# First attention: both halves of x in one queue, contexts first in the other, values ahead of the queries, maxima one step ahead of the sums

### What does this kernel compute?

```python
q = (Q @ W_q).reshape(B, Sq, NUM_HEADS, D_K).transpose(0, 2, 1, 3)
k = K @ W_k
v = V @ W_v
scores = jnp.einsum('bhqd,bkd->bhqk', q, k) / jnp.sqrt(jnp.float32(D_K))
causal = jnp.tril(jnp.ones((Sq, Sk), dtype=bool))
scores = jnp.where(causal[None, None], scores, NEG_INF)
attn = jax.nn.softmax(scores, axis=-1)
out = jnp.einsum('bhqk,bkd->bhqd', attn, v)
out = out.transpose(0, 2, 1, 3).reshape(B, Sq, NUM_HEADS * D_V)
return out @ W_o
...
x = x + _L0_xattn_ref(_layernorm(x, axis=-1), ctx_1024, ctx_1024, ...)
x = x + _L0_ffn_ref(_layernorm(x, axis=-1), ...)
x = x + _L1_xattn_ref(_layernorm(x, axis=-1), ctx_1024, ...)
x = x + _L1_ffn_ref(_layernorm(x, axis=-1), ...)
```

### Which lines change?

Both halves of x go through SyncE's queue; ScalarE's queue begins with the contexts. The constants hold the causal mask once instead of twice, and it is copied twice on the chip. There are 24 rounds of products of ones instead of 34. The values of both batches are made before the first queries and copied before the second part of the query weights is rounded. VectorE finds the maxima of unit s+1 between the two sums of unit s. GpSimd splits and lays out the values one unit later than before.

```diff
@@ prologue: sync, tensor, scalar, vector
-            sp.dma_start(st.x[:, 0, :, :], d["x"][0]).then_inc(st.x_in[0], 16)
+            for b in range(B):
+                sp.dma_start(st.x[:, b, :, :], d["x"][b]).then_inc(st.x_in[b], 16)
...
-            for _ in range(34):
+            for _ in range(24):
...
-            act.dma_start(st.x[:, 1, :, :], d["x"][1]).then_inc(st.x_in[1], 16)
             act.dma_start(ctx_in[:, :, :], d["ctx"].rearrange("p (c k) -> p c k", c=DC)).then_inc(ctx_read, 16)
...
-            for f in range(B):
-                ln.statistics(dve, f, 0, st.x_in[f], 16)
+            ln.statistics(dve, 0, 0, st.x_in[0], 16)
             dve.wait_ge(ctxT_hi, 1)
             nc.vector.tensor_tensor(st.ctxT[1][:, :, :], ctx_in[:, :, :], fp32_of(st.ctxT[0][:, :, :]), ALU.subtract).then_inc(ctxT_lo, 1)
+            ln.statistics(dve, 1, 0, st.x_in[1], 16)
@@ attention0: tensor
-            values(0)
+            for b in range(B):
+                values(b)
             queries(0)
-            values(1)
@@ attention0: scalar
+            act.wait_ge(st.val0_psum, B)
+            nc.scalar.copy(val[0:SK, :, :], o_bank[0:SK, 0:B * dk].rearrange("p (b n) -> p b n", b=B)).then_inc(st.val0_done, 1)
             round_wq(1)
             scale_queries(0)
-            act.wait_ge(st.val0_psum, B)
-            nc.scalar.copy(val[0:SK, :, :], o_bank[0:SK, 0:B * dk].rearrange("p (b n) -> p b n", b=B)).then_inc(st.val0_done, 1)
@@ attention0: vector
-            nc.vector.tensor_copy(causal16[:, :], causal_raw[:, :]).then_inc(c_ready, 1)
+            for b in range(B):
+                last = nc.vector.tensor_copy(causal16[:, b * SK:(b + 1) * SK], causal_raw[:, :])
+            last.then_inc(c_ready, 1)
             split_wq(1)
             nc.vector.memset(zero16[:, :], 0.0)
+            for h in range(HEADS):
+                find_maxima(0, h)
             for s in range(STEPS):
-                if here(s):
-                    for h in range(HEADS):
-                        find_maxima(s, h)
                 if here(s - LAG_T):
                     split_probs(s - LAG_T)
                 if ends_group(s - LAG_T):
                     split_tails((s - LAG_T) // GROUP)
                 if here(s):
+                    add_up(HEADS * s)
+                    invert(HEADS * s)
+                if here(s + 1):
                     for h in range(HEADS):
-                        add_up(HEADS * s + h)
-                        invert(HEADS * s + h)
+                        find_maxima(s + 1, h)
+                if here(s):
+                    add_up(HEADS * s + 1)
+                    invert(HEADS * s + 1)
@@ attention0: gpsimd
-                if t < B:
-                    split_values(t)
-                if t == B:
+                if 0 < t <= B:
+                    split_values(t - 1)
+                if t == B + 1:
                     for b in range(B):
                         lay_out_main(b)
-                if B < t <= 2 * B:
-                    lay_out_tail(t - B - 1)
+                if B + 1 < t <= 2 * B + 1:
+                    lay_out_tail(t - B - 2)
@@ build, constants
-        st.consts = m.sb("consts", [P, P + PAIR + 2 + H + H // DC])
+        st.consts = m.sb("consts", [P, P + SK + 2 + H + H // DC])
```

More of the change, by code:

```diff
@@ L1960, in build @@
         st.mu = m.split("mu", [P, DC, ES])
-        st.consts = m.sb("consts", [P, P + PAIR + 2 + H + H // DC])
-        st.ident, st.causal_raw = st.consts[:, 0:P], st.consts[:, P:P + PAIR]
+        st.consts = m.sb("consts", [P, P + SK + 2 + H + H // DC])
+        st.ident, st.causal_raw = st.consts[:, 0:P], st.consts[:, P:P + SK]
         st.minus_half = m.sb("minus_half", [P, NC])
-        at = P + PAIR
+        at = P + SK
         st.head_mask0, st.tail_mask, st.head_mask1 = st.consts[:, at:at + 2], st.consts[:, at + 2:at + 2 + H], st.consts[:, at + 2 + H:]
@@ L2012, in constants @@
     return {
-        "consts": np.concatenate([np.eye(P), causal, causal, row // DK0 == np.arange(P // DK0), row // TAIL == np.arange(H) % 8,
+        "consts": np.concatenate([np.eye(P), causal, row // DK0 == np.arange(P // DK0), row // TAIL == np.arange(H) % 8,
                                   row // DK1 == np.arange(H // DC)], 1).astype(np.float32),
```

### Where does the old version spend its time?

How to read it: one execution, slowest core, us unless ns; L and a number is a source line. 1 busy time by engine, 2 the same in 40 slices (tenths; PEclk the granted TensorE clock), 3 DMA queues, 4 the chain that set the end, 5 groups by cost and what they waited for, 6 DMA issues and landing times.

```text
span 162.6 us, 3448 instructions; the slowest of 8 cores (159.3 to 162.6 us)
## 1 busy us (share of the span) xinstructions
PE 147.5 (91%) x1224; PEld 132.1 (81%) x1224; DVE 110.9 (68%) x270; ACT 94.5 (58%) x282; POOL 81.0 (50%) x142
## 2 busy tenths in 40 slices
PE   7966989999899999999999999889989998799790
PEld 7966867778789999999899999677978897678270
DVE  0419567888896918878833764989996687674640
ACT  3025368899875659224947464989993343774400
POOL 1400633999949092131599797498966045000000
PEclk9999999999999999999999999999999999999999
DMA  5896001770100340001370000996310000000012
GB/s 154 137 293 241 2 8 19 193 206 2 32 4 0 104 158 0 0 26 23 71 198 21 0 2 2 205 236 120 63 26 4 0 0 0 2 4 0 2 63 70
DMA packets 12001, 10.94 MB, mean 67 GB/s; under 512 B 5752, under 2 KB 10408, under 8 KB 11856
## 3 DMA queue, kind: packets, MB, share of 16 engines
q1 hardware_dynamic: 11408, 10.01, 23.8%
q10 hardware_dynamic: 576, 0.71, 1.6%
HBM read 9.42 MB, written 0.52 MB: 61 GB/s over the span
## 4 chain that ended last, share of the span: by engine, by line
PE 60%; DVE 14%; ACT 8%; DMA 6%; POOL 6%; issue 4%; ACTq 1%; DVEq 0%; POOLq 0%
PE att_p_bank L507 7%; PE ffn_o_bank L1775 7%; DMA early_w_raw<-in_wkv 6%; PE ffn_h_bank L1755 5%; PE att_q_bank L430 4%; PE att_s_bank L908 3%; ACT att_ex L574 2%; PE att_t_bank L462 2%; PE att_s_bank L449 2%; PE att_o_bank L1385 2%; POOL att_prob L1556 2%; DVE att_rsum L1473 2%; PE att_o_bank L490 2%; PE att_p_bank L449 1%; PE att_o_bank L492 1%
## 5 line engine op out<-in xcount | busy, mean ns | idle before, releaser
L1423 ACT ACTIVATE att_ex<-att_s_bank,att_mx 128x77 f32<-128x77 f32 x64 | 16.1, 384 | 2.4 <-DVE att_mx L1468 2.3
L762 POOL TENSOR_TENSOR att_prob<-att_ex,att_rinv 128x256 f32<-128x256 f32 x16 | 10.3, 641 | 6.7 <-DVE att_rinv L662 6.6
L1556 POOL TENSOR_TENSOR att_prob<-att_ex,att_rinv 128x256 f32<-128x256 f32 x16 | 9.9, 618 | 4.3 <-DVE att_rinv L1483 4.3
L236 POOL TENSOR_SCALAR all_var_eps<-all_mean_var 128x2 f32<-128x2 f32 x8 | 1.9, 241 | 19.9 <-DVE all_mean_var L231 19.7
L151 PE MATMUL pro_spare_ps<-all_ones 128*128 128x128 f32 x68 | 10.0, 320 | 1.0 <-POOL all_ones L140 1.0
L151 PEld LDWEIGHTS pro_spare_ps<-all_ones 128*128 128x128 f32 x68 | 9.8, 235 | 1.0 <-POOL all_ones L140 1.0
L656 DVE TENSOR_REDUCE att_rsum<-att_ex 128x4 f32<-128x308 f32 x16 | 7.6, 474 | 3.4 <-ACT att_ex L574 3.2
L507 PE MATMUL att_p_bank<-att_wo_hi,att_oT_hi 128*128 128x256 f32 x32 | 9.5, 296 | 0.0
L1755 PE MATMUL ffn_h_bank<-all_xT_hi,ffn_w_w_hi 128*128 128x256 f32 x32 | 9.3, 291 | 0.0
L1775 PE MATMUL ffn_o_bank<-ffn_w_w_hi,ffn_hT_hi 128*128 128x256 f32 x32 | 9.1, 284 | 0.2 <-DVE all_mu_unit L1869 0.2
L507 PE MATMUL att_p_bank<-att_wo_lo,att_oT_hi 128*128 128x256 f32 x32 | 9.0, 283 | 0.0
(11 more groups left out here) (371 smaller groups left out, 569.8 us busy)
## 6 DMA issues: line engine op xcount, KB each, us to landing
all_raw<-in_L_ffn_w SPq DMA_DIRECT2D x3, 1024.0 KB, 6.7
all_raw<-in_wq SPq DMA_DIRECT2D x4, 256.0 KB, 10.2
all_raw<-in_wo SPq DMA_DIRECT2D x1, 1024.0 KB, 12.3
all_raw<-in_L_ffn_w SPq DMA_DIRECT2D x2, 512.0 KB
all_xn<-in_L_xattn_w_kv SPq DMA_DIRECT2D x1, 512.0 KB, 3.9
out<-moe_y SPq DMA_DIRECT2D x4, 128.0 KB, 1.9
all_val_tail<-all_val SPq DMA_DIRECT2D x8, 52.0 KB
all_x<-in_x ACTq DMA_DIRECT2D x1, 256.0 KB, 3.7
```

What stands on the lines that cost most here:

```text
L762: nc.gpsimd.tensor_tensor(main, e[:, :, 0:MAIN], w.to_broadcast([P, B * NC, MAIN]), ALU.mult).then_inc(p_ready, 1)
L1423: last = nc.scalar.activation(ex[n % RING][:, r, :], s_bank[n % BANKS][:, r * SK:(r + 1) * SK], ACT.Exp, bias=mx[n % BANKS][:, r:r + 1], * ...
L1556: nc.gpsimd.tensor_tensor(main, e[:, :, 0:MAIN].rearrange("p (i h) k -> p i h k", i=2), w.to_broadcast([P, 4, MAIN]).rearrange("p (i h) k ...
```

### How long did it take before?

| | |
|---|---|
| time, median of 2 runs | 164.65 us (163.02 and 166.29) |
| the profiled execution, its own time | 164.62 us |
| its span on the slowest core (core 1), and range of the cores | 162.6 us, 159.3 to 162.6 |
| granted TensorE clock | 1.0 of full speed on every core |
| busy: TensorE, VectorE, ScalarE, GpSimd | 147.5, 110.9, 94.5, 81.0 us |
| chain that ended last | TensorE 60%, VectorE 14%, ScalarE 8%, DMA 6%, GpSimd 6% |
| TensorE busy in 0 to 10, 10 to 14, 14 to 18 us | 9.02, 2.10, 3.32 us |

### What was expected?

The prediction took the kernel to be bound by TensorE where the change acts, with TensorE waiting for loads ahead of that. Its terms, -4.0 - 0.7 + 3.3 = -1.4 us, gave 163.3 us, range 161.0 to 165.6.

### Did it help?

Run time went up by 1.6%.

The changed kernel took 167.07 us in the median of 11 runs (166.27 to 168.24), the kernel before 164.74 us of 10 (163.02 to 166.29). The ratio is 1.0162, 95% interval 1.0122 to 1.0201: slower by 1.6%. The ratio is taken from the means of the executions in the faster of two states, so it is not quite the quotient of the medians.

A forecast was written before the change was run, and what follows sets the result against it.

The forecast's parts named there:

- The layouts: First value product: last tail layout, now behind unit 5's weighting, ends at 45.2 us, 3.3 us later; TensorE idle some 4 us.
- What stands behind the wait: After the layout wait: all is TensorE work, so little of the 3.3 us comes back; no other cost was charged.
- The earlier start: Prologue: with x out of their queue, contexts land near 4 us, weights near 7, constants near 9.5; transposes start 4 us sooner.
- The maxima one step ahead: First steps: the earlier maxima save ScalarE a wait of about 0.7 us.
- The way named for a slower end: Loads limited by what all queues share, weights only 1 us sooner; with the layout's 3.3 us about 166.5 us; no own chance.

### Why was the prediction wrong?

Forecast were 163.3 us, 161.0 to 165.6, slightly faster; measured were 167.07 us against 164.74, slower by 1.6%. The main cause is that the values are laid out one unit later on GpSimd. With that alone put back the changed kernel took 161.35 us (ratio 0.9865 instead of 1.0162), and with that alone added the kernel before became 3.2% slower. It costs twice: TensorE waits 4.0 us for the last layout, and the granted clock, at 1.00 throughout in the profile before, falls to 0.50 in or behind that gap on every core. That is 1.2 GHz instead of 2.4, for some 3 to 10 us.

- **The layouts: mechanism and size right.** The forecast derived that the last tail layout, put behind the weighting of unit 5, and with it behind the maxima of unit 6, would end 3.3 us later and hold TensorE some 4 us. The wait was 4.0 us on each core, where it had been 0.6 to 0.7. From the first scores to the first value product it became 25.45 us instead of 22.55, 2.9 us more, with the small gain of the early maxima in it.

- **What stands behind the wait: the step that failed.** The forecast charged the wait at its own length, since "all behind it is TensorE work": it took that work to run at its old rate. It ran at half rate until the clock came back. With the wait filled by 32 transposes that nothing reads, so that the value product came no sooner, the clock stayed at 1.00 and the kernel was level with the one before (163.82 us, ratio 1.0032 instead of 1.0162). Without the fall of the clock the time lies inside the range of 161.0 to 165.6; with it, it does not. The trace of the kernel before could not answer the question, but could have raised it: on the core shown no wait of TensorE was longer than 1.9 us and the clock never moved, so nothing there said what a gap of 4 us does. The Trainium skill, page "TensorE: Matmul & The Clock Gate", section "Part 1: The HAM clock gate", says that the throttled state is the default and that activity releases it; the trace agrees, on core 1 1.00 before the gap, 0.50 behind it and 1.00 again from 52 us. The longest wait of TensorE on that core in the kernel before:

```profile
PE pro_key_ps L156 <- DVE early_wk_lo L180: 1.9, 1, 1.9
```

- **The earlier start: right in kind, too large.** Expected were 4.0 us; the first scores came 2.9 us sooner (15.76 against 18.68 us, means of the cores; core 6, which lost clock in the prologue, makes the gain smaller: in the three other kernels with the new loads it was 3.4 to 3.5). On core 1 the contexts landed at 5.4 us and not near 4, the weights at 6.7, as expected near 7, but the constants behind them at 11.1 us and not near 9.5, and the transposes of x wait for these: they started at 11.28 us instead of 14.04, 2.8 sooner where 4 were expected. No run separates the loads from the smaller parts of the change in the prologue, the fewer products of ones and the values made ahead of the queries.

- **The maxima one step ahead: not a gain.** Expected were 0.7 us. With the old order put back the kernel took 166.07 us (ratio 1.0153, 1.0027 to 1.0279), no difference that four runs could show. The units come up some 0.4 us sooner, but the second sum of a unit now stands behind maxima that wait for the next scores. The wait for the layouts is 1.0 us longer by both together (4.0 against 3.0), and, where the clock is up by then, a wait of 0.9 us follows, for the probabilities of unit 6, in every profiled execution with the new order and in none with the old. No run had the old order with the layouts early, so what it would give there in time is not shown.

- **The sum.** Means of the eight cores, up to the start of the feed-forward part: -2.9 us at the first scores, +2.9 us up to the first values, +3.3 us from there (30.69 against 27.43), of which the kernel with the filled wait shows 2.3 as clock and leaves 1.0; the wait of 0.9 is the likely rest. Together +3.2 us; the spans differ by 3.3. Forecast for the same three were -4.0, +2.6 and nothing. So of the 4.6 us between forecast and outcome the clock is 2.3, half; the start is 1.1, the rest the layouts and maxima. The way named for a slower end, loads held up by a shared limit and a start only 1 us sooner, was not what happened; that its 166.5 us came close is luck.

### What carries over to other kernels?

When an item moves to a later place in an engine's order, look for who waits for the last of its kind and count on the wait in full (from 0.8 us to 4.0 here, and the first value product came 3.2 us later behind the first scores); and where TensorE would then stand idle for microseconds in a kernel that has run at full clock, price the work behind the gap at half rate too. A consumer that must stand idle for a while can be given work of no use, to keep its clock, but that bought back only part here, about 2.1 of 4.9 us: putting the producer one place earlier gave both. An early start is worth only what the next wait leaves of it, so follow it to that wait before adding it up.

### What did the runs show of the hardware?

After the same wait of 4.0 us, in the same execution, the clock came back at very different times: the mean clock of 0.989 over 162.4 us on core 0 is 3.6 us at half rate, the 0.969 over 165.1 us on core 1 is 10.2 us (twice the missing share of the span). From the first value product to the feed-forward part core 0 took 29.86 us and core 1 31.50. The three cores with the short stay (0, 2 and 7) all took 29.85 to 29.87, the other five 30.68 to 31.50: the longer stay goes with 0.8 to 1.6 us more, and the slowest core sets the time.

A fall was also seen behind a much shorter wait. With the layouts early again, core 7 of the profiled execution fell to a mean of 0.987; its stretches (us of the stretch, TensorE busy and instructions, granted clock, DMA share, GB/s):

```profile
43.00:45.00 2.00, 1.09 (x7) 1.00 0.00 0
45.00:47.00 2.00, 2.00 (x12) 0.88 0.03 8
47.00:49.00 2.00, 2.00 (x11) 0.50 0.00 0
49.00:51.00 2.00, 2.00 (x16) 0.77 0.00 0
```

The gap there is the 0.9 us for the probabilities of unit 6. The other seven cores had the same wait and kept 0.998 to 1.000; why this one fell stays open. In eight of the ten executions of that kernel one core had a mean clock of 0.989 or less, and in seven of these it was the slowest core; where these fell is known for the profiled one only. A wait does not always do it either: on core 6 of the changed kernel the clock fell to 0.50 behind a wait of 1.3 us for the constants, at 10.8 us, while with the layouts early core 5 waited 2.2 us at the same place and kept 1.000.
